# Projecting the second element's keys and the first element's values ahead of the loop

## The edit

Both context buffers are loaded at the start of a cross-attention. Before the queries are placed, TensorE now projects the keys of element 1 into three banks and the values of element 0 through one, and ScalarE copies them; the queries are placed through three banks where there were six. GpSimd spreads element 0 and splits the keys of element 1 before its loop, the corresponding steps inside the loop are left out, and the second and third group of query transfers are issued in step 0. GpSimd waits for the query transfers after the step of element 5 (its loop is cut in two for this) where it waited in step 1. Waits of the unrolled steps are given out anew.

```diff
+NEAR_PAIRS = 3
+RING_BANKS = (0, 1, 2, 7)
+NEXT_BANKS = (7, 4, 5)
...
-            with eng.Fori(1, PAIRS - 1) as it:
-                for h in range(2):
-                    element(it, h)
+            if before_far is None:
+                with eng.Fori(1, PAIRS - 1) as it:
+                    for h in range(2):
+                        element(it, h)
+            else:
+
+                with eng.Fori(1, NEAR_PAIRS) as it:
+                    for h in range(2):
+                        element(it, h)
+                before_far()
+                with eng.Fori(NEAR_PAIRS, PAIRS - 1) as it:
+                    for h in range(2):
+                        element(it, h)
...
             def cross(layer):
                 if layer:
                     sp.wait_ge(S["x_updated"], X_MOE)
-                load_ctx(0, 0)
+                for p in range(2):
+                    load_ctx(p, p)
...
-                    if live(local, 2, 1):
+                    if live(local, 2, 2):
                         if live(local, 0):
                             sp.wait_ge(S["v_ready1"], b + 1)
+                        if peeled(local, 0):
+                            sp.wait_ge(S["v_ready2"], b + 1)
                         load_ctx(h, local + 2)
...
-                    if isinstance(local, int) and local in (0, 1):
-                        stack_queries(layer, local + 1)
+                    if isinstance(local, int) and local == 0:
+                        stack_queries(layer, 1)
+                        stack_queries(layer, 2)
...
+                pe.wait_ge(S["ctx_in1"], 16 * (PAIRS * layer + 1))
+                pe.wait_ge(S["q_step"], Q_STEPS * layer + CHUNKS)
+                for j in range(KC):
+                    project_keys(layer, j, 1, bank(NEXT_BANKS[j]))
+                    if j:
+                        pe.wait_ge(S[f"v_done{j - 1}"], B * layer + 1)
+                    project_values(layer, j, 0, bank(3))
 
                 pe.wait_ge(S["placing"], layer + 1)
-                pe.wait_ge(S["q_step"], Q_STEPS * layer + CHUNKS)
                 pe.wait_ge(S["q_parts"], CHUNKS * layer + 1)
                 for u in range(UNITS):
-                    if u >= 6:
-                        pe.wait_ge(S["q_near"], UNITS * layer + u - 5)
+                    if u >= 3:
+                        pe.wait_ge(S["q_near"], UNITS * layer + u - 2)
                     for i in range(3):
-                        r = mm(bank(u % 6)[:, :CW], placing[:, u, i * D:(i + 1) * D], qpart[i][:, 0:CW], start=(i == 0), stop=(i == 2))
+                        r = mm(bank(u % 3)[:, :CW], placing[:, u, i * D:(i + 1) * D], qpart[i][:, 0:CW], start=(i == 0), stop=(i == 2))
...
-                        if head(local) and live(local, 1):
+                        if peeled(local, 0):
                             pe.wait_ge(S["k_done2"], b + 2)
                         score(0, 0, h, DOUBLES[1])
...
-                    if live(local, 0):
+                    if live(local, 0, 1):
                         pe.wait_ge(S["max_done00"], b + 1)
-                        if head(local) and live(local, 0):
+                        if peeled(local, 1):
                             pe.wait_ge(S[f"ctx_in{h}"], ctx_loads(layer, it, h, 0))
                         project_v(0, h, 2)
+                    if live(local, 0):
                         pe.wait_ge(S["max_done01"], b + 1)
                         score(0, 2, h, DOUBLES[0])
...
-                    if live(local, 1, 1):
+                    if live(local, 1, 2):
                         project_k(0, 1 - h, 3)
...
+                for j in range(KC):
+                    act.wait_ge(S[f"v_ready{j}"], B * layer + 1)
+                    copy_v(j, 0, bank(3))
+                act.wait_ge(S["k_part2"], B * layer + 1)
+                for j in range(KC):
+                    act.wait_ge(S[f"k_ready{j}"], B * layer + 2)
+                    copy_keys(layer, j, bank(NEXT_BANKS[j]))
                 for u in range(UNITS):
                     act.wait_ge(S["q_placed"], UNITS * layer + u + 1)
...
                 pool.wait_ge(S["q_near"], UNITS * (layer + 1))
+                spread(0, 0)
+                split_keys(B * layer + 1, True)
 
                 def element(it, h):
                     local = 2 * it + h
                     b = B * layer + local
-                    if isinstance(local, int) and local == 1:
-
-                        pool.wait_ge(S["q_first"], 16 * STACK * (layer + 1))
-                    if live(local, 1):
+                    if live(local, 1, 1):
                         if live(local, -1):
                             pool.wait_ge(S["st_ready7"], b)
                         spread(local + 1, 1 - h)
-                    if live(local, 2, 1):
+                    if live(local, 2, 2):
...
-                element_loop(pool, element)
+                element_loop(pool, element, lambda: pool.wait_ge(S["q_first"], 16 * STACK * (layer + 1)))
```

More of the change, by code:

```diff
@@ L244, in live, with peeled @@
             return not isinstance(local, int) or first <= local + ahead < B
[L246 to L252, removed]
+        def peeled(local, *these):
+            return isinstance(local, int) and local in these
         def ctx_loads(layer, it, h, ahead):
@@ L264, in group_loop, with element_loop @@
                 body(GROUPS - 2 + p, p, p == 1)
-        def element_loop(eng, element):
+        def element_loop(eng, element, before_far=None):
             for local in range(-1, 2):
                 element(local // 2, local % 2)
-            with eng.Fori(1, PAIRS - 1) as it:
-                for h in range(2):
-                    element(it, h)
+            if before_far is None:
[10 more added lines that the diff above has]
+                        element(it, h)
             for local in range(B - 2, B + 2):
@@ L343, in element @@
                         sp.wait_ge(S["k_part0"], b + 2)
-                        if tail(local) and live(local, -1):
+                        if peeled(local, B - 2):
                             sp.wait_ge(S["st_ready3"], b)
@@ L562, in element @@
                             pe.wait_ge(S["outs_done"], b - 1)
-                        if tail(local) and live(local, -1):
+                        if peeled(local, B):
                             pe.wait_ge(S["max_parts2"], b)
                         turn_max(2)
-                    if live(local, 1, 1):
+                    if live(local, 1, 2):
                         project_k(0, 1 - h, 3)
@@ L578, in element @@
                             pe.wait_ge(S["k_done0"], b + 2)
-                        if tail(local) and live(local, -2):
+                        if peeled(local, B + 1):
                             pe.wait_ge(S["outs_done"], b - 1)
-                        if tail(local) and live(local, -1):
+                        if peeled(local, B):
                             pe.wait_ge(S["max_done32"], b)
@@ L604, in element @@
                         pe.wait_ge(S["v_done1"], b + 1)
+                        if peeled(local, 0):
+                            pe.wait_ge(S["max_done11"], b + 1)
                         score(2, 0, h, DOUBLES[0])
@@ L631, in element @@
                         pe.wait_ge(S[f"ctx_in{h}"], ctx_loads(layer, it, h, 2))
-                        if head(local) and live(local, 1):
-                            pe.wait_ge(S["k_done1"], b + 2)
                         project_k(1, h, 2)
-                        if head(local) and live(local, 1):
-                            pe.wait_ge(S["k_done2"], b + 2)
                         project_k(2, h, 3)
@@ L666, in element @@
                         pe.wait_ge(S["q_stack"], b + 2)
+                        if peeled(local, -1):
+                            pe.wait_ge(S["v_done1"], b + 2)
                         score(0, 1, 1 - h, DOUBLES[0])
@@ L838, in copy_v @@
                 def copy_v(j, vp, at):
-                    rows = ring[:, at, :].rearrange("p (t u e) -> p t u e", t=TPC, e=UD)
+                    rows = at.rearrange("p (t u e) -> p t u e", t=TPC, e=UD)
                     whole = TPC - 1 if j == KC - 1 else TPC
@@ L850, in cross @@
                         act.wait_ge(S["q_zero"], 1)
-                    nc.scalar.copy(qall[:, u, 0:CW], bank(u % 6)[:, :CW]).then_inc(S["q_near"], 1)
+                    nc.scalar.copy(qall[:, u, 0:CW], bank(u % 3)[:, :CW]).then_inc(S["q_near"], 1)
                 def element(it, h):
@@ L857, in element @@
                         act.wait_ge(S["sums_done11"], b - 1)
-                        if tail(local) and live(local, -3):
+                        if peeled(local, B + 1):
                             act.wait_ge(S["fin_done"], b - 2)
@@ L863, in element @@
                         exponent(2)
-                    if live(local, 0):
+                    if live(local, 0, 1):
                         act.wait_ge(S["v_ready0"], b + 1)
-                        copy_v(0, h, 2)
```

(9 more changed lines are left out.)

## The computation

```python
# 16 heads of 8; query: [32, 56, 128], context: [32, 1500, 128]
q = (query @ Wq.T + bq)   # split into heads
k = (context @ Wk.T + bk)
v = (context @ Wv.T + bv)
energy = einsum('bhqd,bhkd->bhqk', q, k) * scale
attn = softmax(energy, axis=-1)
out = einsum('bhqk,bhkd->bhqd', attn, v)
return out @ Wo.T + bo
```

## Where the time went without the edit

| | |
|---|---|
| median of 3 runs | 1877.09 us (1875.69 to 1887.3) |
| profiled execution, own time | 1878.61 us |
| span of the profile | 1876.7 us |
| TensorE matmul busy | 1711.9 us (91%) |
| VectorE busy | 1300.4 us (69%) |
| ScalarE busy | 1199.0 us (64%) |
| GpSimd busy | 870.6 us (46%) |
| chain that ended last | TensorE 44%, GpSimd 36%, ScalarE 11%, VectorE 4% |

### One profiled run, no edit

The page is one execution under the profiler, slowest core; times in us unless marked ns, Lnnn a source line. Parts: engine busy times, 40 slices in busy tenths (PEclk is TensorE's granted clock), DMA queues, the critical chain, the costliest instruction groups (busy, mean ns, idle before and its releaser), DMA issues.

```text
span 1876.7 us, 59931 instructions
## 1 busy us (share of the span) xinstructions
PE 1711.9 (91%) x25472; PEld 1184.2 (63%) x25472; DVE 1300.4 (69%) x2281; ACT 1199.0 (64%) x1777; POOL 870.6 (46%) x360
## 2 busy tenths in 40 slices
PE   6977999999999999986898868999999999999978
PEld 4735777777777777763443535777777777777663
DVE  5774777877777877864233466777778777787842
ACT  2135777777777777771333236777777777777753
POOL 3153666655566665520000345556666555666600
PEclk8887999999999999998999979999999999999999
DMA  3045555555555555530000064555555555555510
GB/s 92 1 99 126 133 137 150 142 145 146 131 132 151 146 142 146 135 96 1 0 0 33 4 147 116 149 140 131 136 151 143 145 146 131 131 147 147 127 35 20
DMA packets 80214, 207.86 MB, mean 111 GB/s; under 512 B 17560, under 2 KB 20640, under 8 KB 79904
## 3 DMA queue, kind: packets, MB, share of 16 engines
q1 hardware_dynamic: 80160, 207.07, 43.3%
HBM read 54.51 MB, written 0.92 MB: 30 GB/s over the span
## 4 chain that ended last, share of the span: by engine, by line
PE 44%; POOL 36%; ACT 11%; DVE 4%; issue 2%; DMA 1%; SPq 1%; POOLq 0%; ACTq 0%; DVEq 0%; PEldq 0%
POOL kT L1258 10%; POOL kroom L1266 10%; PE sums L499 9%; POOL kroom L1254 8%; POOL kroom L1262 8%; ACT kT L805 6%; PE turned L484 6%; PE ring L458 4%; PE ring L452 4%; PE ring L478 4%; PE sums L694 3%; ACT qstack L824 2%; PE turned L706 2%; ACT pT L818 1%; DVE pT L979 1%
## 5 line engine op out<-in xcount | busy, mean ns | idle before, releaser
L1054 DVE TENSOR_REDUCE bankmax<-ring 128x2 f32<-128x1000 f32 x768 | 893.8, 1196 | 275.1 <-PE ring L478 275.0
L818 ACT ACTIVATE pT<-turned 128x1344 f32<-128x1344 f32 x512 | 660.7, 1290 | 190.5 <-PE turned L484 181.9
L1254 POOL TENSOR_TENSOR kroom<-kT,w_zero 128x1500 bf16<-128x1500 f32 x64 | 171.9, 2686 | 526.3 <-ACT kT L805 526.3
L484 PEld LDWEIGHTS turned<-qstack,kstack 128*128 128x128 bf16 x6144 | 333.7, 99 | 125.5 <-issue 75.6
L484 PE MATMUL turned<-qstack,kstack 128*128 128x112 bf16 x6144 | 392.5, 214 | 18.3 <-ACT pT L818 17.9
L499 PE MATMUL sums<-pT,v 128*32 128x112 f32 x12288 | 351.1, 263 | 12.1 <-ACT qstack L824 5.4
L499 PEld LDWEIGHTS sums<-pT,v 128*32 128x32 f32 x12288 | 289.5, 111 | 89.2 <-issue 57.7
L478 PE MATMUL ring<-kstack,qstack 64*64 64x500 bf16 x3072 | 286.3, 394 | 51.5 <-DVE bankmax L1054 21.3
L458 PE MATMUL ring<-w_c_wv,ctx_room 128*128 128x128 f32 x1536 | 218.4, 286 | 3.0 <-DVE bankmax L1054 3.0
L824 ACT CAST qstack<-sums 2x224 bf16<-2x224 f32 (+1 forms) x512 | 171.3, 334 | 63.5 <-PE sums L491 60.5
L458 PEld LDWEIGHTS ring<-w_c_wv,ctx_room 128*128 128x128 f32 x1536 | 187.4, 193 | 18.2 <-issue 14.2
(11 more groups left out here) (210 smaller groups left out, 1378.2 us busy)
## 6 DMA issues: line engine op xcount, KB each, us to landing
kstack<-kroom SPq DMA_DIRECT2D x768, 187.5 KB, 3.7
ctx_room<-ctxT_dram SPq DMA_DIRECT2D x64, 750.0 KB, 5.4
qall<-cT SPq DMA_DIRECT2D x12, 336.0 KB, 5.8
kroom<-m_w_dram SPq DMA_DIRECT2D x1, 1024.0 KB
ctx_room<-m_w_dram SPq DMA_DIRECT2D x1, 1024.0 KB
x<-xT_dram SPq DMA_DIRECT2D x1, 896.0 KB, 4.6
outT_dram<-x SPq DMA_DIRECT2D x4, 224.0 KB, 1.9
kroom<-f_w_dram SPq DMA_DIRECT2D x2, 256.0 KB, 2.7
```

Source lines behind the costliest of these rows:

```text
L484: r = mm(turned_scores[0:KW, kt // TPC, kt % TPC * UW:(kt % TPC + 1) * UW], kstack[:, h, u, AT[kt]:AT[kt] + KW], qstack[h][:, u, :, :], st ...
L818: nc.scalar.activation(pT[:, u].rearrange("p t q -> p (t q)").rearrange("p (j c) -> p j c", j=KC), turned_scores[0:KW, :, :TPC * UW], ACT. ...
L1054: V.tensor_reduce(bankmax[:, at:at + 2, j], ring[:, banks, :KCW], AX.X, ALU.max).then_inc(S[f"max_done{i}{j}"], 1)
L1254: G.tensor_tensor(kpart[0], kT[:], zero(KEYS), ALU.add).then_inc(S["k_part0"], 1)
```

## Expected

It took a ring of waits, not one engine's busy time, to bound the cross-attention stages. Query waits of 10.3 and 9.2 us plus 4 us at the starts gave 23.5 us, from 1877.1 to 1854 us, range 1848 to 1864.

## On the chip

New time over old: 0.9862, so faster.

| | before | changed |
|---|---|---|
| median | 1879.24 us (4 runs, 1875.69 to 1887.3) | 1855.63 us (4 runs, 1848.02 to 1860.93) |
| ratio, 95% interval | | 0.9862 [0.9826, 0.9898] |
| profiled execution, own time | 1878.61 us | 1850.76 us |
| span of the profile | 1876.7 us | 1848.8 us |

The kernel is 1.4% faster, by about 26 us (1879.24 x 0.0138); the medians alone differ by 23.6 us. The work did not shrink, as the first lines of the page after show: busy times are within 9 us of those before on every engine. What went is mostly idle time.

The account below looks back on a forecast made before the run.

Parts of the forecast that it names:

- The sum: Whole kernel: 10.3 + 9.2 + 4 = 23.5 us gained, so 1877.1 becomes about 1854 us.
- The query wait: GpSimd before element 2's spread, both cross-attention stages: waits of 10.26 and 10.00 us go, returning 10.3 and 9.2 us.
- the change moves that wait: GpSimd's wait for query transfers goes to element 6, where the transfers are long over; 10.3 and 9.2 us gained.
- the ring: Cross-attention loop: GpSimd's split, ScalarE and TensorE, then key copies wait on each other; 8.40 us steady GpSimd idle.
- The start: Start of each cross-attention stage: projections fill TensorE's 6.16 us idle, element 0 loses work; 2 us net per stage.
- the first spread: Stage start: ScalarE must copy the new projections ahead of the queries, so the first query spread comes 1.2 us later.
- The earlier split: Element 0: keys are split earlier, so ScalarE's copies stop waiting for GpSimd near its end; within 2 us per stage.
- VectorE's 1.60 us stall: Element 0: VectorE's stall while values are projected, 1.60 us, is lost; counted within 2 us net per stage.
- The context load: Early context load frees little, as VectorE's maxima ended at the same moment as that transfer; no size given.
- The way to a slower kernel: Wait only hid element 2's key landing, and copies plus fewer banks delay starts 3 us: 1883 us; over 1% slower 0.02.

Follow-up runs that it names:

- three kernels with the old start: The kernel before (1881.8 us), it with the third query group issued in step 0 (1858.2 us), and it with GpSimd's wait moved to element 6 (1881.35 us).
- three with the new one: The changed kernel (1855.63 us), it with query transfers issued and awaited as before (1872.11 us), and it with GpSimd's wait back in step 1 (1854.76 us).
- the start part alone: The changed kernel with the third query group issued and GpSimd's wait placed in step 1 again; 1872.11 us against 1881.8 us for the kernel before, ratio 0.9957.

## Review

### Why the prediction was right in its sum, and where it was wrong

**The main cause.** About 20 of the 26 us come from the place of one query transfer per stage in the queue, and not from the projections ahead of the loop. Before the change the third group of query transfers was issued in step 1, behind the twelve key transfers of element 2, at 174.47 us of the span, and landed at 179.00 us; GpSimd stood 10.26 us for it in the first cross-attention and 10.00 us in the second. With that group issued in step 0 and nothing else changed, the kernel took 1858.2 us against 1881.8 us (ratio 0.9894 [0.9864, 0.9925]), with no idle time left there. In its trace the time from the split of element 2 to that of element 3 is 21.59 us in the first stage and 21.70 us in the second, where it was 32.03 and 31.09 us: 19.8 us in all.

**The sum.** The forecast was 1854 us, 23.5 us below the kernel before; measured were 1855.63 us, and a gain of about 26 us by the ratio (23.6 us between the medians, 1879.24 less 1855.63). The sum came close although one term kept its size for another reason than the forecast gave, and the other was about 3 us too small.

**The query wait: size right, reason wrong.** The forecast was that GpSimd's 10 us waits end because the change moves them to element 6, and that 10.3 and 9.2 us come back. Between the splits of elements 2 and 3 the trace gives 10.5 and 9.4 us. But the step "the change moves that wait" failed as the cause. With GpSimd's wait moved alone the kernel took 1881.35 us, ratio 0.9999 [0.9981, 1.0017]: VectorE has a second wait for the same transfers at the end of step 1, outside the diff, and stood 7.07 us in it. With that wait put back in step 1 of the changed kernel it took 1854.76 us, as the changed kernel does (1855.63 us). What returned the time was the earlier issue, which the forecast did not credit. It said that nothing else in the ring moves with the wait, and so left out VectorE's wait; this did no harm only because the change issues the transfers earlier as well. That the size of the term still came out was luck.

**The start: right in direction, forecast too small.** The forecast was 2 us net per stage. From the last part of element 0's split to the split of element 2 the profile after is 2.9 and 4.4 us shorter than the profile before; over three kernels with the old start and three with the new one the means differ by 3.5 us in each stage. With the start part alone the kernel took 1872.11 us against 1881.8 us (8 us, ratio 0.9957 [0.9931, 0.9982]). One term was wrong in sign: the first spread, forecast 1.2 us later. It came 0.9 us sooner in the first stage and 1.8 us sooner in the second, counted from the last part of GpSimd's first split: 11.40 and 11.07 us where it was 12.30 and 12.88 (11.39 to 12.88 over the three kernels with the old start). With the same amount of matmuls added to the kernel before, their results unused, it came 10.13 and 10.09 us after. The difference to the changed kernel, 1.3 and 1.0 us, fits the cost of the copies ahead of the queries, which had been estimated at 1.2 us. What the forecast left out is the clock. TensorE idled 6.16 us before it placed the queries, and placed them at a granted clock of 0.70, mostly the 1.2 GHz level, nine matmuls in 3.52 us. After filled time it placed them at 1.00, the 2.4 GHz level, nine in 1.86 us. The Trainium skill, "TensorE: Matmul & The Clock Gate", section "What's actually happening", states that the throttled state is the default and that activity releases it; the trace agrees, at 0.70 with the idle time against 1.00 with it filled. How much of the start's gain this is on its own is shown by the kernel before with the unused matmuls added: the interval from the first split's last part to element 2's split fell from 45.36 to 42.95 us and from 44.95 to 42.07 us, by 2.4 and 2.9 us, with all of element 0's work still in place. In that kernel too the split of element 1 came sooner, by 1.0 and 2.8 us, as it follows the first spread.

**The earlier split: named, and the start's gain hangs on it.** The forecast said that ScalarE's copies would no longer wait for GpSimd in step 0. With GpSimd's split of element 1 held back by about 7.5 us in the changed kernel, the interval from the first split's last part to element 2's split grew from 42.50 to 45.14 us in the first stage and from 40.60 to 44.14 us in the second, near the 45.36 and 44.95 us of the kernel before. The split then began where it used to (20.54 us after the last part of the first split, 20.29 us before the change). So with the split at its old place neither the earlier first spread nor the value projections and VectorE's 1.60 us stall taken out of element 0 bring anything that shows. The shares of the clock, of the split and of the work taken out are not separate sums: nothing of the first was left with the split held, and the last was not tried by itself.

**The context load.** The forecast that the early load frees little was not tried alone. Before, the key projections of element 2 were released by the transfer at 140.47 us, and VectorE was free at about 140.3 us; after, VectorE releases them, at 137.66 us. First the kernel before, then the changed one:

```profile
140.57 3.67 PE L452 MATMUL ring<-ctx_room,w_c_wk 128*128 128x500 f32 x4 [0.58 <-DMA ctx_room<-ctxT_dram]
```

```profile
137.66 3.68 PE L465 MATMUL ring<-ctx_room,w_c_wk 128*128 128x500 f32 x4 [0.38 <-DVE bankmax L1083]
```

These rows suggest that the load had to come earlier for VectorE's gain to pass. No run had the load by itself, so how much of the gain that is stays open.

**The way to a slower kernel.** It was said that the query wait might only hide the landing of element 2's keys. With the query transfers issued early, the split of element 3 follows the spread after 8.13 us of idle time, about as in the steady loop (8.2 to 8.4 us): the keys did not hold it up.

### What to carry to other kernels

When an engine waits for a transfer, read first when the transfer was issued and what stood ahead of it in its queue; a transfer whose data has long been ready belongs ahead of the bulk ones, and moving it can make any move of the wait superfluous. Before a wait is moved, look up every engine that waits on the same semaphore: the next one takes over the idle time. Work that is brought forward into TensorE's idle time can pay twice, for its own time and for the clock at which what follows runs; here unused work in that place already shortened the start of a stage by 2.4 and 2.9 us. When one change holds several edits, run each alone: here the edit that its name does not mention brought most of the gain.

### What the runs showed of the hardware that was not expected

Matmuls whose results nobody reads made the query placing faster by themselves: in the second stage, where the granted clock before the change was 0.54 in the idle stretch and 0.65 in the placing, the first spread came 2.8 us sooner with them, at 1.00 in both stretches. The columns are stretch, length, busy time and instructions of PE, PEld (TensorE's weight load), DVE, ACT and POOL, granted clock, DMA share and GB/s; first the kernel before, then the kernel before with the matmuls added:

```profile
1083.00:1088.50 5.50, 0.51 (x2) 0.28 (x3) 5.40 (x7) 0.00 (x0) 3.11 (x2) 0.54 0.41 119
1088.50:1096.00 7.50, 6.98 (x24) 2.74 (x21) 4.43 (x11) 4.20 (x8) 0.00 (x0) 0.65 0.97 216
```

```profile
1081.00:1086.20 5.20, 5.20 (x30) 3.75 (x30) 5.10 (x4) 0.00 (x0) 4.00 (x2) 1.00 0.28 74
1086.20:1092.20 6.00, 4.81 (x26) 2.28 (x24) 5.63 (x14) 4.26 (x8) 0.00 (x0) 1.00 0.91 213
```

The stretch between the two cross-attentions, where the code is the same in all kernels, differs between profiled executions by more than some effects looked for here: from the last query spread of the first stage to the last part of the second stage's first split it took 273.89 us before the change, 273.15 us after, and 279.35 us in the kernel with GpSimd's wait moved alone. Terms of a few microseconds were therefore read from intervals inside a stage, not from spans.
